# Two chained cross-attention layers on eight cores: helpers cut into halves and quarters, and every engine's program written out as one straight sequence

## The chip, the cores and the metric

The kernel runs on the eight cores of one Trainium2 chip. The batch of 64 is split evenly: each core runs the same program on 8 batch elements and no core waits for another. The metric is the device time of the slowest core in microseconds (us), lower being better.

## What is computed

Two transformer blocks follow one another on `x` (64 x 128 x 128), with a context of 77 rows of 128 features per batch element. Both have 16 heads of 64 features. Cut to what matters (the norms' weights, masks and biases are all applied):

```python
def layer0(x, ctx):                      # grouped-query: 4 key/value heads
    q = rope(rmsnorm(x) @ Wq);  k = rope(rmsnorm(ctx) @ Wk);  v = rmsnorm(ctx) @ Wv
    h = x + softmax(q @ k.T / 8 + mask) @ v @ Wo
    n = rmsnorm(h)
    return h + (silu(n @ Wgate) * (n @ Wup)) @ Wdown

def layer1(x, ctx):                      # content + relative position + segment
    q = x @ Wq;  k = ctx @ Wk;  v = ctx @ Wv;  r = pos @ Wr
    s = (q + cb) @ k.T + rel_shift((q + pb) @ r.T) + segment((q + sb) @ se.T)
    f = layernorm(softmax(s / 8 - 1e30 * mask) @ v @ Wo + x)
    return layernorm(relu(f @ W1 + b1) @ W2 + b2 + f)
```

## The kernel before, in words

The program is written in Bass by hand: five engine programs (TensorE, ScalarE, VectorE, GpSimd, SyncE) that meet only at semaphores. Each engine runs its instructions strictly in the order in which they stand, so an instruction that waits holds up all that stand behind it on its engine.

One batch element is one unit of work, 128 queries on the 128 partitions. For an element of the first block TensorE projects queries and keys (`project`, `project_kv`, L85 to L87, three products of split parts each), VectorE and GpSimd apply the rotary embedding (`rope_sin` L1083 and L1084, `rope` L1095, `rope_cos` L1379, `rope_keys` L1390 to L1394), TensorE transposes the queries (`transpose_q` L412), makes scores (`scores0` L422), VectorE adds the mask and takes row maxima (`mask_max` L1062, L1065), ScalarE takes exponentials (`exps` L821, one instruction per head), VectorE sums, inverts and scales (`normalise` L1071, L1073, L1075), TensorE transposes the probabilities (`transpose_probs` L433), ScalarE copies them out (`evict_probs` L773), TensorE weighs the values (L439), and `project_out0` (L451) follows. The MLP of the block is `transpose_normed0` (L457), `gate_and_up` (L465), `silu` on VectorE (L1100, L1104) and `down0` (L476, L477). The second block has the same shape with `project_q1` (L496, copied out by `evict_q1` L1173), `scores1` (L545), `add_max` (L1197, L1201), `weigh_values1` (L568), `project_out1` (L577), `transpose_normed1` (L585), `up1` (L594) and `down1` (L606). The probabilities `P`, their transposes `PT` and the table `T` exist once and serve both blocks. The rotated queries lie in the memory of `T` and so carry its name in the rows.

The position scores are made for four elements at a time by eight calls of `positions` (L513). Each piece fills two PSUM banks, which ScalarE (L888) and VectorE (L1180) copy to `ev`; SyncE stores them to a scratch in HBM and reads them back shifted as `BD`. GpSimd adds a mask table to `BD` (`masked_positions` L1444), and VectorE adds both to `T` (`add_positions` L1186). The mask table itself is made by `mask_table` (L1426) and `mask_table_again` (L1430) on GpSimd.

What sets the order is a software pipeline with fixed steps. On each engine a loop calls, for every step `t`, one function `step0(t)` for the first block and `step1(t - 9)` for the second. `step0(t)` works on the attention of element `t`, the queries of `t + 1` and `t + 2`, and the MLP of `t - 1` and `t - 2`. Within a step the order is the same for all `t`, apart from conditions for the steps in which the eight position pieces lie (`BD_STEPS`). On TensorE `pieces_out` and `layer_out` keep a tally of what was written to the shared PSUM banks 3 to 5 and wait for all of it to be copied out. The whole is one loop:

```python
            for step in range(FIRST_STEP, END_STEP):
                if step == LAG - 2:
                    rows_and_segments(-1)
                step0(step)
                step1(step - LAG)
```

Of the kernel before, what the change touches and what calls it, by code (L numbers as in the profile page):

```python
# [21 lines left out]
CC = NH // 2  # L22
# [85 lines left out]
def build(nc, d, out):  # L108
    with ExitStack() as ctx:
# [21 lines left out]
        def part(tile, first, shape):  # L131
# [63 lines left out]
                       "p_normed pv_ready at_out wo_ready xp_ready sq2_ready mean2_ready rstd2_ready hn_ready hnt_ready "   # L195
                       "hnt_out gate_ready up_ready tanh_ready silu_ready ht_ready down_ready x1t_out")
        g = sems("pr", "head_ready small_ready zeroed r_ready rb_out pb_out pb_cols dseb_ready w_ready w_out dw_out wc_out w_stored w_skewed "
                       "wm_ready qw_scaled vw_high vw_split key_ready key_out seg_ready nm_ready")
        e = sems("l1", "q_ready q_out bd_ready bd_out_act bd_out_dve dd_ready ds_ready t_seg bd_masked t_ready v_ready v_out "
                       "s_ready s_added s_max p_ready pt_ready pt_out sum_ready sum_inv p_normed pv_ready at_out wo_ready "  # L200
                       "y_ready stat1 var1 rstd1 nrm1 z1_ready zb_ready zt_ready zt_out h_ready ht_out down_ready w_ready "
# [101 lines left out]
        def _(pe):  # L303

            issued = {"r": 0, "w": 0, "key": 0, "q": 0, "bd": 0}
            reached = {}

            def reach(name, sem, value):

                if value > reached.get(name, 0):  # L310
                    pe.wait_ge(sem, value)
                    reached[name] = value

            def pieces_out():

                reach("rb_out", g["rb_out"], issued["r"])
                reach("pb_out", g["pb_out"], issued["r"])
                reach("w_out", g["w_out"], issued["w"])
                reach("key_out", g["key_out"], issued["key"])
                reach("q_out", e["q_out"], issued["q"])  # L320
                reach("bd_out_act", e["bd_out_act"], issued["bd"])
                reach("bd_out_dve", e["bd_out_dve"], issued["bd"])

            def layer_out(step):

                reach("ht_ready", a["ht_ready"], upto_last(step - 1))
                reach("xp_ready", a["xp_ready"], upto_last(step))
                reach("hnt_out", a["hnt_out"], upto_last(step - 1))
                if step >= LAG:
                    reach("x1t_out", a["x1t_out"], B)  # L330
                    reach("y_ready", e["y_ready"], step - LAG)

            def project_relative(c2s):
                pe.wait_ge(w_in["relative"], 16 * len(LOADS["relative"]))
                for c2 in c2s:
                    bank = 3 + c2 % 3

                    at_least(pe, g["rb_out"], c2 - 2)
                    at_least(pe, g["pb_out"], c2 - 2)
                    for k in range(2):  # L340
                        c = 2 * c2 + k
                        mm = nc.tensor.matmul(ps[:, bank, k * J:(k + 1) * J], t["wr1"][:, c * 128:(c + 1) * 128], t["pos"][:, :],
                                              start=True, stop=True)
                    mm.then_inc(g["r_ready"], 1)
                    issued["r"] += 1

            def project_keys(pair, pieces, banks):

                if 0 in pieces:
                    pe.wait_ge(w_in["projections"], 16 * len(LOADS["projections"]))  # L350
                for j in pieces:
                    at_least(pe, g["key_out"], KEY_PIECES * pair + j - 1)
                    for k in range(2):
                        c = 2 * j + k
                        mm = nc.tensor.matmul(ps[:, banks[j % 2], k * 2 * C:(k + 1) * 2 * C], t["wk1"][:, c * 128:(c + 1) * 128],  # L355
                                              ctxT[:, 2 * pair:2 * pair + 2, :].rearrange("h b c -> h (b c)"), start=True, stop=True)
                    mm.then_inc(g["key_ready"], 1)
                    issued["key"] += 1

            def position_biases(c2s, first):  # L360

                pe.wait_ge(g["pb_cols"], 1)
                pe.wait_ge(g["dseb_ready"], 1)
                for c2 in c2s:
                    pe.wait_ge(g["pb_out"], c2 + 1)
                    at_least(pe, g["w_out"], 2 * c2)
                    for k in range(2):
                        for u in range(2):
                            mm = nc.tensor.matmul(ps[:, first + u, k * JW:(k + 1) * JW], ones[half(u), :], PB[half(u), 2 * c2 + k, :],
                                                  start=True, stop=True)  # L370
                    mm.then_inc(g["w_ready"], 1)
                    issued["w"] += 2

            def segment_weights():

                pe.wait_ge(g["dseb_ready"], 1)
                pe.wait_ge(w_in["projections"], 16 * len(LOADS["projections"]))
                for c in range(CC):
                    nc.tensor.matmul(ps[:, 2, 256 + 2 * c:256 + 2 * c + 2], t["wqT"][:, c, :], dseB[:, c, :], start=True, stop=True)
# [1186 lines left out]
```

## Time and profile before

| what | us |
|---|---|
| median of 3 runs | 348.77 (348.49 to 350.15) |
| the profiled execution | 349.07 |
| its span on the slowest core (core 4) | 347.2 |
| spans of the eight cores | 344.3 to 347.2 |
| busy: VectorE | 242.0 (70%) |
| busy: ScalarE | 213.4 (61%) |
| busy: GpSimd | 131.0 (38%) |

The span runs from the first to the last instruction of a core; 1.87 us of the profiled execution lie outside it. A row of the timeline gives start, duration, engine, line and operation, the tile written and read, and in brackets how long the engine had been idle just before, with what ended the wait. `PE` is TensorE, `DVE` VectorE, `ACT` ScalarE, `POOL` GpSimd. `PEclk` is the granted TensorE clock as a share of full speed (2.4 GHz).

### The profile page before, as it was taken

To read this page: it belongs to the slowest core of one execution; us is meant where nothing else is said; L and a number is where in the kernel's file an instruction comes from. 1 tells how busy PE (TensorE), PEld (TensorE's weight loads), DVE (VectorE), ACT (ScalarE), POOL (GpSimd) and SP (SyncE) were. 2 spreads that over 40 slices of the span, in tenths; PEclk is the share of its full clock that TensorE was granted. 3 is DMA by queue.
4 is the path that set the end of the run, shared out by engine and by line. 5 is a ranking of instruction groups with operands and counts; after the bars stand their busy time and mean duration, and the time that the engine had idled before them with its cause. 6 is when DMAs were issued, how large, how long until landed. Compare 5 with 4: busy or idle time off the path is not lost.

```text
span 347.2 us, 6056 instructions; the slowest of 8 cores (344.3 to 347.2 us)
## 1 busy us (share of the span) xinstructions
PE 295.6 (85%) x2048; PEld 256.9 (74%) x2048; DVE 242.0 (70%) x440; ACT 213.4 (61%) x594; POOL 131.0 (38%) x115
## 2 busy tenths in 40 slices
PE   0886988989898989859788997999998989898873
PEld 0675766858596969559685997888898879797863
DVE  3797397686888888876614878573765784868654
ACT  3488797887858585921624135654778577674841
POOL 0627044271818182830006306051242644445031
PEclk9987698999999999969899898999999999999998
DMA  7996010101026100000635300222450303000000
GB/s 160 279 309 153 0 32 2 32 0 32 3 84 166 46 1 9 0 8 28 268 133 185 100 3 0 102 102 116 192 202 2 107 3 110 0 9 9 3 8 25
DMA packets 14934, 26.23 MB, mean 76 GB/s; under 512 B 5507, under 2 KB 10680, under 8 KB 14776
## 3 DMA queue, kind: packets, MB, share of 16 engines
q1 hardware_dynamic: 14904, 25.84, 23.3%
q8 instruction: 17, 0.28, 0.3%
q14 instruction: 13, 0.11, 0.1%
HBM read 16.54 MB, written 9.29 MB: 74 GB/s over the span
## 4 chain that ended last, share of the span: by engine, by line
PE 57%; DVE 18%; ACT 14%; issue 7%; DMA 1%; SPq 1%; POOL 1%; DVEq 0%; POOLq 0%; ACTq 0%
PE ps L545 9%; ACT P L821 8%; PE ps L513 6%; PE ps L422 5%; PE ps L465 5%; PE ps L568 4%; PE ps L496 4%; PE ps L433 4%; DVE RS L1071 3%; PE ps L355 3%; DVE P L1075 2%; PE ps L476 2%; PE ps L85 2%; DVE QB L1083 2%; DVE T L1095 2%
## 5 line engine op out<-in xcount | busy, mean ns | idle before, releaser
L821 ACT ACTIVATE P<-P,MX 128x77 f32<-128x77 f32 x256 | 67.5, 355 | 0.7 <-DVE MX L1201 0.7
L433 PE MATMUL ps<-ident,P 128*77 128x128 f32 x256 | 35.9, 286 | 15.4 <-DVE P L1075 15.2
L773 ACT COPY PT<-ps 77x512 f32<-77x512 f32 x64 | 34.0, 587 | 18.4 <-PE ps L433 18.4
L433 PEld LDWEIGHTS ps<-ident,P 128*77 128x77 f32 x256 | 29.3, 152 | 19.4 <-DVE P L1075 18.8
L1438 POOL TENSOR_TENSOR T<-segf,DS 128x1232 f32<-128x1232 f32 x8 | 18.1, 2266 | 60.8 <-DVE QT L1211 60.8
L1071 DVE TENSOR_REDUCE RS<-P 128x8 f32<-128x616 f32 x32 | 25.3, 791 | 20.1 <-ACT P L821 20.0
L1075 DVE TENSOR_TENSOR P<-P,RS 128x616 f32<-128x616 f32 x32 | 30.7, 958 | 1.1
L782 ACT COPY AT<-ps 128x512 f32<-128x512 f32 x32 | 18.7, 588 | 19.5 <-PE ps L568 13.2
L1197 DVE TENSOR_TENSOR P<-ps,T 128x616 f32<-128x616 f32 x16 | 12.7, 796 | 23.8 <-PE ps L545 23.8
L1448 POOL TENSOR_TENSOR rs<-ve,halfneg 128x1 f32<-128x1 f32 x16 | 13.9, 881 | 33.4 <-DVE ve L1237 33.4
L1379 POOL TENSOR_TENSOR T<-QE,rope_q 128x1024 f32<-128x1024 f32 x7 | 19.2, 2742 | 11.2 <-ACT QE L830 11.2
L1444 POOL TENSOR_TENSOR BD<-BD,WM 128x1232 f32<-128x1232 f32 x8 | 21.4, 2675 | 2.2 <-DMA BD<-bd_scratch 2.2
L1414 POOL TENSOR_TENSOR rs<-ms,halfneg 128x1 f32<-128x1 f32 x8 | 4.8, 602 | 46.1 <-DVE ms L1118 46.1
L888 ACT COPY ev<-ps 128x432 f32<-128x432 f32 x16 | 8.2, 520 | 21.4 <-PE ps L513 21.4
L1062 DVE TENSOR_TENSOR P<-ps,MK 128x616 f32<-128x616 f32 x16 | 12.7, 796 | 12.1 <-PE ps L422 12.0
L422 PE MATMUL ps<-KT,QT 128*128 128x154 f32 x128 | 20.5, 314 | 0.8 <-ACT KT L790 0.8
L412 PEld LDWEIGHTS ps<-ident,T 128*128 128x128 f32 x64 | 8.8, 168 | 15.4 <-DVE T L1095 13.8
L422 PEld LDWEIGHTS ps<-KT,QT 128*128 128x128 f32 x128 | 19.0, 205 | 1.4 <-ACT KT L790 1.2
L412 PE MATMUL ps<-ident,T 128*128 128x128 f32 x64 | 11.1, 330 | 8.2 <-DVE T L1095 8.2
L496 PE MATMUL ps<-x1T,wq 128*128 128x128 f32 x128 | 17.4, 294 | 0.9 <-DVE HT L1104 0.9
L465 PE MATMUL ps<-HNT,wgu 128*128 128x128 f32 x128 | 17.3, 293 | 0.8 <-ACT x1T L800 0.4
L465 PEld LDWEIGHTS ps<-HNT,wgu 128*128 128x128 f32 x128 | 16.8, 207 | 1.6 <-issue 0.6
(157 smaller groups left out, 758.1 us busy)
## 6 DMA issues: line engine op xcount, KB each, us to landing
bd_scratch<-ev SPq DMA_DIRECT2D x32, 216.0 KB, 2.6
BD<-bd_scratch SPq DMA_DIRECT2D x8, 848.5 KB, 5.7
w_scratch<-BD SPq DMA_DIRECT2D x1, 1648.0 KB, 7.3
wo<-in_wo_dram SPq DMA_DIRECT2D x2, 512.0 KB, 7.5
WM<-w_scratch SPq DMA_DIRECT2D x1, 616.0 KB, 5.6
P<-in_wq_dram SPq DMA_DIRECT2D x2, 256.0 KB, 4.8
XT<-in_xT_dram SPq DMA_DIRECT2D x8, 64.0 KB
XC<-in_x_dram SPq DMA_DIRECT2D x8, 64.0 KB
```

The source lines that it names most:

```text
L412: mm = nc.tensor.transpose(ps[:, 6 + k, (c % 4) * S:(c % 4 + 1) * S], QA[:, 2 * c:2 * c + 2, :].rearrange("q u d -> q (u d)"), ident[:, :])
L422: mm = nc.tensor.matmul(ps[:, S_BANKS[2 * k + i // 2], (i % 2) * 2 * C:(i % 2 + 1) * 2 * C], QT0[:, 4 * k + i, :], KT0[:, k, :, :].rearran ...
L433: mm = nc.tensor.transpose(ps[0:C, S_BANKS[n], (slot % 4) * S:(slot % 4 + 1) * S], P[:, slot, :], ident[:, :])
L465: mm = nc.tensor.matmul(ps[:, 3 + k // FC, k % FC * S:(k % FC + 1) * S], wgu[:, k * 128:(k + 1) * 128], HNT[:, :], start=True, stop=True)
L496: mm = nc.tensor.matmul(ps[:, banks[k], i * S:(i + 1) * S], t["wq1"][:, c * 128:(c + 1) * 128], x1T[:, b, :], start=True, stop=True)
L513: mm = nc.tensor.matmul(ps[:, banks[i // 2], (i % 2) * 2 * CW:(i % 2 + 1) * 2 * CW], QT1[group][:, 4 * k + i, GS * tile:GS * (tile + 1), : ...
L545: mm = nc.tensor.matmul(ps[:, S_BANKS[2 * k + i // 2], (i % 2) * 2 * C:(i % 2 + 1) * 2 * C], QT1[f // GB][:, 4 * k + i, :, f % GB], KT1[:, ...
L773: nc.scalar.copy(PT[:, 4 * n:4 * n + 4, :], ps[0:C, S_BANKS[n], :].rearrange("c (n q) -> c n q", n=4)).then_inc(s["pt_out"], 1)
L821: last = nc.scalar.activation(P[:, n, :], P[:, n, :], ACT.Exp, bias=MX[:, n:n + 1])
L1071: nc.vector.tensor_reduce(RS[:, h], P[:, h, :], AX.X, ALU.add).then_inc(s["sum_ready"], 1)
L1075: nc.vector.tensor_tensor(P[:, h, :], P[:, h, :], bcast_last(RS[:, h], C), ALU.mult).then_inc(s["p_normed"], 1)
L1444: nc.gpsimd.tensor_tensor(BD[p][:, :, 0:C], BD[p][:, :, 0:C], WM[:, :, :], ALU.add).then_inc(e["bd_masked"], 1)
```

## The change

Every engine's loop over steps, with `step0`, `step1`, `pieces_out` and `layer_out`, is gone. In its place stands one straight list of calls per engine, 8 elements long, in an order that is not the same for any two elements. So that calls can stand apart, the helpers are cut: `project_out0` and `project_out1` become `project_out` with two halves of four matrices, `gate_and_up` becomes `gate` and `up0`, `project`, `project_q1` and the keys go by halves or pieces, `transpose_probs` and `exps` by quarters (`exps` signals four times per element, where it signalled twice), `normalise` becomes `sums` and `weigh`, `silu` becomes `gate_times` and `up_times`, `norms` becomes `statistics`, `variance`, `centre` and `normed`. Waits that a helper carried for the reuse of a buffer or bank now stand as lines of their own in the list where they are needed. The arithmetic, tiles, banks and DMAs stay, SyncE's program is the same, and each engine issues as many instructions as before (VectorE 442, ScalarE 596, GpSimd 119).

```diff
-            def project_out0(m):
-                pe.wait_ge(a["at_out"], 2 * (m + 1))
-                at_least(pe, a["hnt_out"], m)
-                if m > 0:
-                    pieces_out()
...
+            def project_out(m, part, s):
+
+                pe.wait_ge(s["at_out"], 2 * m + part + 1)
+                for c in range(4 * part, 4 * part + 4):
+                    mm = nc.tensor.matmul(ps[:, 5 if s is a else 4, 0:H], AT[:, c, :], (wo0 if s is a else t["wo1"])[:, c, :],
+                                          start=(c == 0), stop=(c == CC - 1))
+                mm.then_inc(s["wo_part"], 1)
...
-            def exps(f, k, s):
-                act.wait_ge(s["s_max"], 2 * f + k + 1)
+            def exps(f, q, s):
+                act.wait_ge(s["s_max"], 2 * f + q // 2 + 1)
                 MX = MX0 if s is a else MX1
-                for n in range(8 * k, 8 * k + 8):
+                for n in range(4 * q, 4 * q + 4):
                     last = nc.scalar.activation(P[:, n, :], P[:, n, :], ACT.Exp, bias=MX[:, n:n + 1])
                 last.then_inc(s["p_ready"], 1)
...
+            def sums(f, k, s):
+                h, RS = slice(8 * k, 8 * k + 8), (RS0 if s is a else RS1)
+                dve.wait_ge(s["p_ready"], 4 * f + 2 * k + 2)
...
+            transpose_q(7, 0)
+            weigh_values0(6, 1)
+            pe.wait_ge(e["bd_out_dve"], 1)
+            pe.wait_ge(e["bd_out_act"], 1)
+            positions(2, (4, 5))
...
```

On VectorE, around the first eight position pieces (copied from `ps` to `ev`) and the softmax of the last element of the first block (mask into `P`, maxima `MX0`, sums `RS0`), the list before is:

```order
L1062 TENSOR_TENSOR P<-ps,MK1 128x616
L1065 TENSOR_REDUCE MX0<-P 128x8
L1180 COPY ev<-ps 128x432 x4
L1071 TENSOR_REDUCE RS0<-P 128x8
L1073 RECIPROCAL RS0<-RS0 128x8
L1075 TENSOR_TENSOR P<-P,RS0 128x616
L1180 COPY ev<-ps 128x432 x2
```

and now, from the first mask of that element on:

```order
L1504 TENSOR_TENSOR P<-ps,MK1 128x616
L1654 COPY ev<-ps 128x432
L1510 TENSOR_REDUCE MX0<-P 128x8
L1654 COPY ev<-ps 128x432
L1504 TENSOR_TENSOR P<-ps,MK1 128x616
L1510 TENSOR_REDUCE MX0<-P 128x8
L1515 TENSOR_REDUCE RS0<-P 128x8
L1517 RECIPROCAL RS0<-RS0 128x8
L1522 TENSOR_TENSOR P<-P,RS0 128x616
L1654 COPY ev<-ps 128x432 x2
```

The fifth and sixth piece moved ahead of the sums and the scaling; the first four now stand ahead of the mask.

On GpSimd, at the last element's rotary product (`T` from `QE`) and the two passes over the mask table `WM`, the list before is:

```order
L1379 TENSOR_TENSOR T<-QE,rope_q 128x1024
L1390 TENSOR_TENSOR KA<-KS,rope_k 77x256
L1391 TENSOR_TENSOR KR<-KS,rope_k 77x4x32
L1392 TENSOR_TENSOR KR<-KS,rope_k 77x4x32
L1394 TENSOR_TENSOR KA<-KA,KR 77x256
L1430 TENSOR_TENSOR WM<-WM,cmask 128x1232
```

and now:

```order
L2086 TENSOR_TENSOR KA<-KA,KR 77x256
L2115 TENSOR_TENSOR WM<-WM,WC 128x1232
L2071 TENSOR_TENSOR T<-QE,rope_q 128x1024
L2103 TENSOR_TENSOR rs2<-ms2,halfneg 128x1
L2119 TENSOR_TENSOR WM<-WM,cmask 128x1232
```

The second pass stands behind an `rs2` (the rsqrt of the MLP norm) that needs element 5's MLP input, and the first pass moved to just ahead of the rotary product.

On TensorE, between the two halves of a second-block element's probability transposes (L433 before, L380 now), the list of a late step before is:

```order
L433 MATMUL ps<-ident,P 77x128 x8
L606 MATMUL ps<-w2,HT 128x128 x4
L433 MATMUL ps<-ident,P 77x128 x8
```

and now, for element 5:

```order
L380 MATMUL ps<-ident,P 77x128 x8
L85 MATMUL ps<-wq_low,ctxT_part_high 77x512
L86 MATMUL ps<-wq_high,ctxT_part_low 77x512
L87 MATMUL ps<-wq_high,ctxT_part_high 77x512
L492 MATMUL ps<-HNT,w1 128x128 x4
L451 MATMUL ps<-ident,x1T 128x128
L380 MATMUL ps<-ident,P 77x128 x8
```

The gap between the halves holds half a value projection, `up1` and one transpose where it held `down1`.

## Rows read from the trace of the kernel before

**Rows 1.** The page: TensorE's busy time, and the chain that ended last.

```profile
PE 295.6 (85%) x2048; PEld 256.9 (74%) x2048; DVE 242.0 (70%) x440; ACT 213.4 (61%) x594; POOL 131.0 (38%) x115
PE 57%; DVE 18%; ACT 14%; issue 7%; DMA 1%; SPq 1%; POOL 1%; DVEq 0%; POOLq 0%; ACTq 0%
```

**Rows 2.** Busy time by stretch: stretch, length, PE, PEld, DVE, ACT, POOL, PEclk, DMA, GB/s.

```profile
106.30:124.00 17.70, 16.09 (x121) 13.61 (x120) 15.12 (x25) 12.32 (x36) 9.13 (x9) 1.00 0.28 68
...
141.70:181.20 39.50, 30.76 (x178) 27.39 (x176) 24.60 (x33) 16.41 (x42) 8.55 (x7) 0.87 0.23 92
...
250.90:266.20 15.30, 15.27 (x123) 14.29 (x123) 9.57 (x20) 11.75 (x33) 3.64 (x3) 1.00 0.35 122
...
326.90:347.20 20.30, 11.54 (x106) 10.21 (x106) 10.38 (x39) 6.94 (x21) 4.22 (x8) 0.92 0.05 14
```

**Rows 3.** The timeline: the last element's rotary add, then the same in an earlier step.

```profile
146.99 4.16 DVE L1095 TENSOR_TENSOR T<-T,QB 128x1024 f32<-128x1024 f32 x1
147.49 2.57 POOL L1430 TENSOR_TENSOR WM<-WM,cmask 128x1232 f32<-128x1232 f32 x1
151.20 1.97 PE L412 MATMUL ps<-ident,T 128*128 128x128 f32 x8 [4.35 <-DVE T L1095]
153.22 3.42 PE L496 MATMUL ps<-x1T,wq 128*128 128x128 f32 x16
...
92.51 1.36 DVE L1095 TENSOR_TENSOR T<-T,QB 128x1024 f32<-128x1024 f32 x1
93.93 1.09 PE L412 MATMUL ps<-ident,T 128*128 128x128 f32 x8 [0.43 <-DVE T L1095]
95.44 2.05 PE L496 MATMUL ps<-x1T,wq 128*128 128x128 f32 x16 [0.29 <-DVE HT L1104]
```

**Rows 4.** The timeline of TensorE: the first eight position pieces and what follows.

```profile
158.57 9.15 PE L513 MATMUL ps<-RB,QT1a 128*128 128x216 f32 x48
169.92 4.80 PE L513 MATMUL ps<-RB,QT1a 128*128 128x216 f32 x16 [2.20 <-DVE ev L1180]
175.52 0.30 PE L457 MATMUL ps<-ident,HN 128*128 128x128 f32 x1 [0.79 <-DVE ev L1180]
```

**Rows 5.** The timeline of TensorE between the blocks.

```profile
189.47 0.30 PE L457 MATMUL ps<-ident,HN 128*128 128x128 f32 x1 [1.30 <-DVE QT1b L1173]
190.12 3.62 PE L465 MATMUL ps<-HNT,wgu 128*128 128x128 f32 x16 [0.36 <-ACT HNT L810]
...
200.70 1.95 PE L465 MATMUL ps<-HNT,wgu 128*128 128x128 f32 x16
...
213.86 1.68 PE L433 MATMUL ps<-ident,P 128*77 128x128 f32 x8 [1.97 <-DVE P L1075]
```

**Rows 6.** The timeline of TensorE: second halves of the probability transposes, second block.

```profile
269.45 1.10 PE L433 MATMUL ps<-ident,P 128*77 128x128 f32 x8 [1.29 <-DVE P L1075]
...
315.51 1.10 PE L433 MATMUL ps<-ident,P 128*77 128x128 f32 x8 [1.29 <-DVE P L1075]
...
329.89 1.10 PE L433 MATMUL ps<-ident,P 128*77 128x128 f32 x8 [1.01 <-DVE P L1075]
```

**Rows 7.** The timeline: the first two elements' softmax, and a scaling in a later step.

```profile
32.01 1.99 PE L433 MATMUL ps<-ident,P 128*77 128x128 f32 x8 [2.44 <-DVE P L1075]
...
48.04 2.83 DVE L1075 TENSOR_TENSOR P<-P,RS 128x616 f32<-128x616 f32 x1
...
89.68 0.80 DVE L1075 TENSOR_TENSOR P<-P,RS 128x616 f32<-128x616 f32 x1
```

**Rows 8.** The timeline, the softmax of a middle element of the first block.

```profile
88.61 0.80 DVE L1071 TENSOR_REDUCE RS<-P 128x8 f32<-128x616 f32 x1 [1.28 <-ACT P L821]
90.53 1.10 PE L433 MATMUL ps<-ident,P 128*77 128x128 f32 x8 [0.87 <-DVE P L1075]
```

**Rows 9.** The timeline of TensorE in the last element.

```profile
331.32 1.97 PE L568 MATMUL ps<-PT,QB 77*64 77x128 f32 x32 [0.33 <-ACT PT L773]
...
333.96 2.05 PE L577 MATMUL ps<-wo,AT 128*128 128x128 f32 x16 [0.42 <-ACT AT L782]
```

More of the change, by code:

```diff
@@ L347, in project_keys @@
[L347 to L372, printed above, removed]
+            def project_relative(c2):
+                pe.wait_ge(w_in["relative"], 16 * len(LOADS["relative"]))
+                for k in range(2):
+                    c = 2 * c2 + k
+                    mm = nc.tensor.matmul(ps[:, 3 + c2 % 3, k * J:(k + 1) * J], t["wr1"][:, c * 128:(c + 1) * 128], t["pos"][:, :],
+                                          start=True, stop=True)
+                mm.then_inc(g["r_ready"], 1)
@@ new lines, in project_keys @@
+            def project_keys(pair, j, bank):
+                if pair == 0 and j == 0:
+                    pe.wait_ge(w_in["projections"], 16 * len(LOADS["projections"]))
+                for k in range(2):
+                    c = 2 * j + k
+                    mm = nc.tensor.matmul(ps[:, bank, k * 2 * C:(k + 1) * 2 * C], t["wk1"][:, c * 128:(c + 1) * 128],
+                                          ctxT[:, 2 * pair:2 * pair + 2, :].rearrange("h b c -> h (b c)"), start=True, stop=True)
+                mm.then_inc(g["key_ready"], 1)
@@ new lines, in _ @@
+            down0(1)
+            pe.wait_ge(a["x1t_out"], 2)
+            gate(2)
+            transpose_probs(4, 0, a)
+            transpose_probs(4, 1, a)
+            project_out(3, 1, a)
+            weigh_values0(4, 0)
+            transpose_probs(4, 2, a)
+            transpose_probs(4, 3, a)
+            transpose_k(5)
+            up0(2)
+            weigh_values0(4, 1)
+            pe.wait_ge(a["kt_out"], 6)
+            project_kv(6)
+            transpose_q(5, 0)
+            transpose_q(5, 1)
@@ new lines, in _ @@
+            pe.wait_ge(a["ht_ready"], 3)
+            project_q1(1, 0, 4)
+            scores0(5, 0)
+            project_q1(1, 1, 5)
+            scores0(5, 1)
+            down0(2)
+            pe.wait_ge(a["s_masked"], 11)
+            project(6, 0)
+            pe.wait_ge(e["q_out"], 4)
+            transpose_normed0(3)
+            transpose_k(6)
+            project(6, 1)
+            gate(3)
+            project_out(4, 0, a)
+            project_out(4, 1, a)
+            pe.wait_ge(a["q_out"], 13)
@@ new lines, in _ @@
+            transpose_q(6, 1)
+            down0(3)
+            pe.wait_ge(e["q_out"], 6)
+            transpose_normed0(4)
+            pe.wait_ge(a["at_out"], 12)
+            scores0(6, 0)
+            scores0(6, 1)
+            gate(4)
+            pe.wait_ge(a["s_masked"], 13)
+            project(7, 0)
+            up0(4)
+            project_out(5, 0, a)
+            project_out(5, 1, a)
+            pe.wait_ge(a["q_out"], 15)
+            transpose_probs(6, 0, a)
+            transpose_k(7)
@@ L885, in evict_positions @@
+            def evict_positions(n, bank):
                 act.wait_ge(e["bd_ready"], n + 1)
```

2249 lines of the change are left out of this document (1461 added, 788 removed).

## The prediction

> **What bounds the kernel now.** I read the page first, then the chain that ended last, then busy time by stretch, then the timeline wherever TensorE stood still. TensorE is busy 85% of the span and holds 57% of the chain, VectorE 18% [rows 1]; DMA holds 1%. So the time is TensorE's work plus its holes, and a new order can only move the holes: no instruction is added or taken away. The stretches show where the holes are [rows 2]. In a middle step of the first block (17.70 us) TensorE is busy 16.09, VectorE 15.12: two engines near their limit. In the step of the second block from 250.90 it is busy 15.27 of 15.30, nothing to gain. In the stretch from 141.70, with the first position pieces, it is busy only 30.76 of 39.50, at a mean granted clock of 0.87, so its work there was also slower than need be. The last stretch is busy 11.54 of 20.30, most of it one element's chain with nothing left to put beside it. The sum below is made against the profiled execution's 349.07, which is 0.30 above the median of the runs, 348.77.
>
> **The change, part by part.**
>
> *Last rotary add, first block.* The add took 4.16 us where it takes 1.36 in another step, because GpSimd's second pass over the mask table (2.57) was running; TensorE stood 4.35 for it [rows 3]. After that hole the granted clock was at its lower level, 1.2 GHz: eight transposes took 1.97 against 1.09, the query projection 3.42 against 2.05, so 0.88 + 1.37 = 2.25 more. In the new list the second pass waits behind an rsqrt that needs the next MLP input, so it can't be in flight at the add, and two position pieces stand ahead of the transposes that wait for it. Gone: 4.35 + 2.25 = 6.60.
>
> The Trainium skill (SBUF — State Buffer, section Who interferes with whom) says that a VectorE instruction with two SBUF inputs and a GpSimd instruction that reads SBUF exclude each other for their whole length, issue order deciding. The trace agrees with 4.16 against 1.36. By that rule the new order is safe only where VectorE comes first, which is the slower rival below.
>
> *Position pieces.* Pieces 4 and 5 were copied out by VectorE only after it had summed and scaled half the softmax: TensorE stood 2.20, then 0.79 for the last copy, and 16 matmuls at the lower clock took 4.80 against 9.15 / 3 = 3.05 [rows 4]. That is 2.20 + 0.79 + 1.75 = 4.74. In the new list both copies stand ahead of the sums, and transposes and scores stand between the pieces, so each copy has a matmul group to hide behind. If a copy were late again, the cost is what stands here. Gone: 4.74.
>
> *What I charge this stretch.* GpSimd's first pass and last rotary product now come just when VectorE scales element 6's probabilities. One collision on the path costs 2.83 - 0.80 = 2.03 [rows 7]. I charge one: the stretch gives 6.60 + 4.74 - 2.03 = 9.31.
>
> *Between the blocks.* The transpose of the normed MLP input shares a bank with the second-block queries and waited 1.30 for VectorE to copy them out, then 0.36; gate and up after it took 3.62 at the lower clock against 1.95, so 1.67 more [rows 5]. In the new list this transpose stands ahead of the query projection, not behind it. Gone: 1.30 + 0.36 + 1.67 = 3.33. Later TensorE stood 1.97 for the second half of the first second-block softmax; half a query projection (about 1.95 / 2, priced like gate and up, which are also 16 passes) now fills that gap, another 0.97. Together 4.30.
>
> *Second-block steps.* Four times TensorE stood 1.29 and once 1.01 between the halves of the probability transposes, 6.17 in all [rows 6]; only `down1` lay between. Now other work lies there, but the exponentials that are waited for still queue on ScalarE behind copies and `relu`, and VectorE takes LayerNorm pieces ahead of its sums. Bounds: nothing, or all 6.17. I take half, 3.09, because the filling roughly matches one hole and the queue ahead of the sums grows.
>
> *First two elements.* TensorE stood 2.44 for the second half of element 0's softmax, and element 1's scaling took 2.83 against 0.80 beside GpSimd's rotary product [rows 7]. Now a second-block weight product and a key piece lie between the quarters; I count 1.0 of the 2.44, since the fourth quarter of the exponentials also moved back. The scaling now stands ahead of the rotary product, whose input is copied out later: 2.03. Together 3.03, between 0 and 4.47.
>
> *Middle steps of the first block.* TensorE's holes are 0.87 [rows 8], 0.43 and 0.29 [rows 3], 1.59 a step. But VectorE is busy 15.12 of 17.70 and already waits 1.28 a step for exponentials [rows 8], and in the new ScalarE list a query copy, a key and value copy and an `x1` copy stand between the exponentials of the second half. So the hole can close or VectorE can wait twice: over four steps from 4 x 1.59 = 6.4 gained to 4 x 1.28 = 5.1 lost. I take 0, in the middle, as VectorE has no room for either to win clearly.
>
> *Last element.* `project_out` by halves can start when half the attention is copied: 0.33 + 0.42 = 0.75 [rows 9]. The rest of that chain keeps its order. The 133 instructions that newly carry a wait (61 on TensorE, 26 on VectorE, 46 on ScalarE) I cost at nothing: nearly all the waits stand for a bank or buffer that was copied out earlier, and where that copy is late I have counted the hole.
>
> **Sum.** 9.31 + 4.30 + 3.09 + 3.03 + 0 + 0.75 = 20.48. 349.07 - 20.48 = 328.6 us.
>
> **Rivals.**
>
> *VectorE becomes the bound.* For it: 15.12 busy of 17.70, and more work is queued ahead of its sums. Against it: in the second block it is busy 9.57 of 15.30 [rows 2]. Then the position holes stay (4.74), the second-block steps give nothing (3.09), and two middle steps wait once more (2 x 1.28 = 2.56): 328.6 + 10.4 = 339.0.
>
> *Every hole is filled.* For it: the holes are short and the work beside them plentiful. Then the second block gives the other 3.09, the middle steps 6.4, and no collision is paid (2.03): 328.6 - 11.5 = 317.1.
>
> *The path moves off TensorE.* The position scores go through HBM before the second block can start; if that transfer, not TensorE, ends the middle of the program, the gains of 9.31 and 4.30 are waited away, and with them half of the rest, (3.09 + 3.03 + 0.75) / 2 = 3.4: 328.6 + 17.0 = 345.6. The page's 1% of DMA in the chain speaks against it. A weaker form, in which all is given back, is no change: 349.
>
> *Slower: VectorE meets GpSimd.* The place is the scaling of the probabilities, 16 halves in the second block, against GpSimd's products over all heads; the price 2.03 each on the path [rows 7]. Ten collisions more than now eat the gain (20.48 / 2.03 = 10.1); all 16 give 349.07 - 20.48 + 16 x 2.03 = 361.1. For it: the new list no longer repeats, so a good meeting in one step says nothing of the next. Against it: TensorE's other work hides part of each, and most scalings follow right behind the small copy that lets GpSimd's product start, so VectorE comes first.
>
> **How the numbers follow.** The forecast has 0.51, VectorE as bound 0.23, all holes filled 0.12, the path off TensorE or no change 0.07 (0.02 of it at 345.6, 0.05 at no change), the collisions 0.07. Half a per cent, 1.7 us, is about what a measurement of this kernel tells from no change. Faster: 0.51 + 0.23 + 0.12 + 0.02 = 0.88; same 0.05; slower 0.07. The range runs from 316, just under the case with all holes filled, to 345, which takes in VectorE as bound with two or three collisions more (339.0 + 3 x 2.03 = 345.1) and leaves out no change and slower (0.12) and a little at either end.
>
> **What would show it.** Right: the stretch from element 6's probability transposes to the end of the eight pieces and the `down0`, gate and output products behind them takes about 30 us, not 39.50; the 4.35 and 2.20 holes are gone; the granted clock there is near 1.00; TensorE's share of the span rises from 85% to about 90%. The middle steps keep their 17.7, the second-block steps lose about half a hole each. Wrong: scalings or rotary adds of over 2 us on VectorE beside a long GpSimd product, with TensorE waiting for them; VectorE over 95% busy in the middle steps; or `T` waiting for `BD` from HBM.

## The result, and the profile after

The changed kernel takes 331.17 us, the median of 4 runs (329.96 to 332.12), against 348.91 for the kernel before beside it: a ratio of 0.948, 95% interval 0.944 to 0.953. The profiled execution took 331.85 and its slowest core, core 3, 330.1. A median further down can hold an execution in which one die of the chip ran slower at a lower clock; the ratios leave such executions out.

The page of the changed kernel, TensorE's busy time and the chain that ended last, against [rows 1]:

```profile
PE 292.6 (89%) x2048; PEld 254.3 (77%) x2048; DVE 231.7 (70%) x440; ACT 213.6 (65%) x594; POOL 117.4 (36%) x115
PE 70%; DVE 12%; ACT 10%; issue 4%; DMA 1%; POOL 1%; SPq 1%; POOLq 0%; DVEq 0%; ACTq 0%
```

TensorE's idle time fell from 347.2 - 295.6 = 51.6 us to 330.1 - 292.6 = 37.5, and VectorE and ScalarE lost share of the chain to it. The view of busy time by stretch, core 3, columns as in [rows 2]:

```profile
108.41:125.78 17.37, 17.03 (x131) 14.55 (x130) 15.23 (x27) 12.45 (x36) 7.03 (x12) 1.00 0.32 106
...
143.03:171.50 28.47, 27.89 (x188) 25.31 (x189) 21.30 (x35) 17.69 (x46) 5.92 (x3) 1.00 0.32 128
171.50:195.95 24.45, 24.01 (x171) 21.18 (x170) 17.64 (x31) 9.96 (x30) 13.29 (x7) 0.96 0.29 108
...
263.74:283.45 19.71, 17.33 (x123) 15.55 (x124) 13.77 (x26) 15.15 (x45) 6.98 (x5) 0.91 0.14 49
...
311.18:330.10 18.92, 11.13 (x108) 10.04 (x106) 9.76 (x37) 7.30 (x21) 4.32 (x8) 0.89 0.06 18
```

The second row is the one to see: it covers the work of the 39.50 us of [rows 2] and the first eight probability transposes of the last element besides, has 188 matmuls for 178, and takes 28.47 with 0.58 of idle time at full clock. The fourth is the new weak place. The timeline of TensorE on core 3 shows what is left:

```profile
29.19 1.11 PE L380 MATMUL ps<-ident,P 128*77 128x128 f32 x4 [2.88 <-ACT QE L1071]
...
68.30 0.33 PE L401 MATMUL ps<-ident,HN 128*128 128x128 f32 x1 [1.57 <-ACT KT L1084]
69.17 0.66 PE L380 MATMUL ps<-ident,P 128*77 128x128 f32 x4 [0.54 <-DVE P L1522]
69.66 1.69 PE L408 MATMUL ps<-HNT,wgu 128*128 128x128 f32 x8
...
165.41 1.10 PE L380 MATMUL ps<-ident,P 128*77 128x128 f32 x8 [0.58 <-DVE P L1522]
...
263.74 1.33 PE L380 MATMUL ps<-ident,P 128*77 128x128 f32 x8 [1.41 <-DVE P L1522]
...
283.28 0.33 PE L485 MATMUL ps<-ident,HN 128*128 128x128 f32 x1 [1.38 <-DVE QT L1682]
```

The holes of [rows 3] and [rows 4] are gone (165.41 is the next wait after the pieces), and of those of [rows 5] 0.40 is left, at 195.95. The hole of 2.44 in [rows 7] is not: it is 2.88 now. At 68.30 stands a new one, for a key copy that ScalarE does behind eight exponentials, and eight gate matmuls behind it take 1.69 us at the lower clock, where eight others at 168.68 take 1.06.

The last two holes are collisions, in the same timeline for VectorE and GpSimd on core 3:

```profile
257.90 5.13 POOL L2131 TENSOR_TENSOR BD<-BD,WM 128x1232 f32<-128x1232 f32 x2
...
260.45 3.23 DVE L1522 TENSOR_TENSOR P<-P,RS 128x616 f32<-128x616 f32 x1
...
279.58 2.59 POOL L2131 TENSOR_TENSOR BD<-BD,WM 128x1232 f32<-128x1232 f32 x1 [3.37 <-DMA BD<-bd_scratch]
...
280.27 2.56 DVE L1522 TENSOR_TENSOR P<-P,RS 128x616 f32<-128x616 f32 x1
```

and the first of them again on core 0, the fastest:

```profile
255.66 5.78 POOL L2131 TENSOR_TENSOR BD<-BD,WM 128x1232 f32<-128x1232 f32 x2
...
258.20 0.80 DVE L1522 TENSOR_TENSOR P<-P,RS 128x616 f32<-128x616 f32 x1
```

On all eight cores this scaling starts 2.54 or 2.55 us after GpSimd's first pass, just where the second begins (257.90 + 5.13 / 2 = 260.47 on core 3). On four cores it took 3.23, held for 3.23 - 0.80 = 2.43 of the second pass; on the other four it took 0.80, and the two passes 5.78 - 5.13 = 0.65 longer. The Trainium skill (SBUF — State Buffer, section Who interferes with whom) says that such a pair excludes each other and that issue order decides. The exclusion agrees: on every core one was held for most of the length of the other; which of them was issued first lies below what these rows resolve. The eight cores make a small experiment of their own:

| core | scalings of element 4 and 5 over 1.9 us | span, us |
|---|---|---|
| 0 | none | 323.3 |
| 1, 4, 5, 7 | one (2.74; 2.81; 3.23; 2.21) | 325.5, 326.9, 325.4, 324.1 |
| 2, 3, 6 | both (3.23 and 2.56 to 2.63) | 327.9, 330.1, 328.8 |

Since all cores run one program, it is useful to see where the time lies on average. The start of the first probability transpose of an element, averaged over the eight cores, and the mean span:

| kernel | block 1, element 6 | element 7 | block 2, element 0 | end |
|---|---|---|---|---|
| before | 141.0 | 179.1 | 208.6 | 345.7 |
| changed | 141.7 | 164.0 | 194.2 | 326.5 |
| changed, mask adds held (second version below) | 142.2 | 164.6 | 194.6 | 324.8 |

The first six elements gained nothing (0.7 us later), elements 6 and 7 with the step into the second block gained 67.6 - 52.5 = 15.1, the second block 137.1 - 132.3 = 4.8.

### The profile page after: what moved, and what is told of

Same layout as the page of the kernel before. It is cut to its first block, busy times and chain, and to the rows that moved or that the text cites. A ratio compares the mean times of both kernels' runs of the same rounds, so it can differ in the third digit from the quotient of the medians.

```text
span 330.1 us, 5762 instructions; the slowest of 8 cores (323.3 to 330.1 us)
## 1 busy us (share of the span) xinstructions
PE 292.6 (89%) x2048; PEld 254.3 (77%) x2048; DVE 231.7 (70%) x440; ACT 213.6 (65%) x594; POOL 117.4 (36%) x115
## 4 chain that ended last, share of the span: by engine, by line
PE 70%; DVE 12%; ACT 10%; issue 4%; DMA 1%; POOL 1%; SPq 1%; POOLq 0%; DVEq 0%; ACTq 0%
PE ps L463 9%; PE ps L380 8%; PE ps L443 6%; PE ps L395 6%; ACT P L1064 5%; PE ps L479 5%; PE ps L433 5%; PE ps L387 5%; PE ps L373 3%; PE ps L365 3%; DVE MX L1510 2%; DVE P L1522 2%; PE ps L492 2%; PE ps L85 2%; PE ps L318 2%
## 5 line engine op out<-in xcount | busy, mean ns | idle before, releaser
L1020 ACT COPY PT<-ps 77x512 f32<-77x512 f32 x64 | 35.4, 585 | 24.3 <-PE ps L380 24.2
L380 PE MATMUL ps<-ident,P 128*77 128x128 f32 x256 | 37.8, 287 | 8.5 <-DVE P L1522 4.7
L380 PEld LDWEIGHTS ps<-ident,P 128*77 128x77 f32 x256 | 30.5, 154 | 15.1 <-DVE P L1522 8.5
L2125 POOL TENSOR_TENSOR T<-segf,DS 128x1232 f32<-128x1232 f32 x8 | 19.8, 2478 | 41.7 <-DVE DS L1673 39.1
L395 PE MATMUL ps<-wo,AT 128*128 128x128 f32 x256 | 33.3, 277 | 0.0
L395 PEld LDWEIGHTS ps<-wo,AT 128*128 128x128 f32 x256 | 31.5, 194 | 0.8 <-issue 0.2
L1024 ACT COPY AT<-ps 128x512 f32<-128x512 f32 x32 | 18.8, 589 | 14.7 <-PE ps L479 10.6
L1510 DVE TENSOR_REDUCE MX<-P 128x8 f32<-128x616 f32 x32 | 25.3, 792 | 0.8
L2071 POOL TENSOR_TENSOR T<-QE,rope_q 128x1024 f32<-128x1024 f32 x7 | 17.6, 2508 | 17.9 <-ACT QE L1071 17.9
L2135 POOL TENSOR_TENSOR rs<-ve,halfneg 128x1 f32<-128x1 f32 x16 | 10.0, 633 | 32.2 <-DVE ve L1698 25.1
L387 PE MATMUL ps<-PT,VA 77*64 77x512 f32 x64 | 18.2, 646 | 1.2 <-ACT PT L1020 1.2
L433 PEld LDWEIGHTS ps<-x1T,wq 128*128 128x128 f32 x128 | 15.8, 196 | 2.7 <-DVE HT L1550 1.7
L433 PE MATMUL ps<-x1T,wq 128*128 128x128 f32 x128 | 17.0, 283 | 0.7 <-DVE HT L1550 0.7
```

The costliest lines, as they stand in the source:

```text
L380: mm = nc.tensor.transpose(ps[0:C, S_BANKS[n], (slot % 4) * S:(slot % 4 + 1) * S], P[:, slot, :], ident[:, :])
L387: mm = nc.tensor.matmul(ps[half(u), k, :], VA0[m % 2][:, 2 * k + u, :], PT[:, 8 * k + u:8 * k + 8:2, :], start=True, stop=True)
L395: mm = nc.tensor.matmul(ps[:, 5 if s is a else 4, 0:H], AT[:, c, :], (wo0 if s is a else t["wo1"])[:, c, :], start=(c == 0), stop=(c == CC ...
L433: mm = nc.tensor.matmul(ps[:, bank, i * S:(i + 1) * S], t["wq1"][:, c * 128:(c + 1) * 128], x1T[:, b, :], start=True, stop=True)
L1020: nc.scalar.copy(PT[:, 4 * n:4 * n + 4, :], ps[0:C, S_BANKS[n], :].rearrange("c (n q) -> c n q", n=4)).then_inc(s["pt_out"], 1)
L1510: nc.vector.tensor_reduce(MX[:, 8 * k:8 * k + 8], P[:, 8 * k:8 * k + 8, :], AX.X, ALU.max, negate=True).then_inc(s["s_max"], 1)
```

## Experiments

Times are medians; each ratio is to runs of the kernel before on the same chip. In the diffs `-` and `+` are lines of an engine's list.

**One edit at a time, put into the kernel before.** The second mask pass one step later:

```diff
-                if t_ == 5:
+                if t_ == 6:
                     mask_table_again()
```

> Kernel before, with the second pass over the mask table moved one step later on GpSimd (behind the rsqrt of element 5's MLP), nothing else. Theory (the prediction's term): the rotary add takes 1.4 us instead of 4.16, TensorE's 4.35 us hole shrinks to about 0.4 as in the other steps and the 2.25 us of lower clock behind it go: 348.9 - 6.2 = 342.7. Rival: TensorE only comes sooner to the position pieces, whose copies wait for the softmax on VectorE, which comes sooner by 2.8 alone: 348.9 - 2.8 = 346.

Measured 346.90, ratio 0.9945 (0.9923 to 0.9967): about 1.9 us, nearer the rival's 2.8 than the theory's 6.2. TensorE's timeline on core 2, and the busy time by stretch for 6 us from that row on:

```profile
148.23 1.97 PE L412 MATMUL ps<-ident,T 128*128 128x128 f32 x8 [1.82 <-DVE T L1095]
```

```profile
148.23:154.23 6.00, 6.00 (x28) 6.00 (x29) 3.39 (x8) 2.03 (x5) 3.10 (x2) 0.50 0.04 11
```

The hole shrank by 2.53, the length that the add lost, and 1.82 stayed: VectorE itself reaches the add later than TensorE the transposes. The clock still fell to 1.2 GHz.

The copies of the position pieces earlier on VectorE:

```diff
-                for n in tiles[0:4]:
+                for n in tiles[0:6]:
                     evict_positions(n, BD_BANKS[n % 2])
                 if active(t_ + 1):
                     normalise(t_ + 1, 0, a, RS0)
-                for n in tiles[4:6]:
+                for n in tiles[6:8]:
                     evict_positions(n, BD_BANKS[n % 2])
                 if active(t_ + 1):
                     normalise(t_ + 1, 1, a, RS0)
-                for n in tiles[6:8]:
-                    evict_positions(n, BD_BANKS[n % 2])
```

> Kernel before, with VectorE's copies of position pieces 4 and 5 ahead of the first softmax half and of pieces 6 and 7 ahead of the second, nothing else. Theory (the prediction's term): the holes of 2.20 and 0.79 us and 1.75 us of lower clock go: 348.9 - 4.7 = 344.2. Rival: the softmax, now behind the copies, is late instead, and TensorE waits for it after the pieces: gain under 2 us, 347 or more.

Measured 346.92, ratio 0.9949 (0.9927 to 0.9971): about 1.8 us, the rival's size. It was not the softmax that took the rest, though. TensorE on core 0, and the last of these places in the kernel before:

```profile
167.25 3.16 PE L513 MATMUL ps<-RB,QT1a 128*128 128x216 f32 x16 [0.57 <-DVE ev L1180]
...
191.94 1.94 PE L476 MATMUL ps<-HT,wd 128*128 128x128 f32 x8 [2.31 <-DVE HT L1104]
```

```profile
195.80 1.16 PE L476 MATMUL ps<-HT,wd 128*128 128x128 f32 x8 [0.21 <-DVE HT L1104]
```

The hole at the pieces shrank from 2.20 to 0.57, and 2.31 instead of 0.21 opened further on, at `down0` between the blocks (0.31 to 2.31 over the eight cores). Its input stands on VectorE behind the add of the positions (L1186), which takes 3.81 us there. Both edits together:

> Kernel before, with both the second mask pass later and the copies of pieces 4 to 7 ahead of the softmax halves. Alone these gave about 1.9 and 1.8 us by the ratios (0.9945 and 0.9949) where the prediction counted 6.60 and 4.74. Theory (each alone left another hole over 0.5 us in the same stretch, and the lower clock with it): together 348.5 - 3.7 = 344.8 if they only add up; if removing both keeps the clock up, 348.5 - 8 = 340.5 or less. Rival (VectorE's chain holds the end of the stretch): together no more than the better one, 347.

Measured 345.08, ratio 0.9899 (0.9863 to 0.9935), 3.5 us: they only add up. TensorE on core 7:

```profile
148.56 1.97 PE L412 MATMUL ps<-ident,T 128*128 128x128 f32 x8 [1.82 <-DVE T L1095]
...
166.72 3.16 PE L513 MATMUL ps<-RB,QT1a 128*128 128x216 f32 x16 [1.04 <-DVE ev L1180]
170.67 0.31 PE L457 MATMUL ps<-ident,HN 128*128 128x128 f32 x1 [0.79 <-DVE ev L1180]
...
191.76 1.16 PE L476 MATMUL ps<-HT,wd 128*128 128x128 f32 x8 [1.01 <-DVE HT L1104]
```

Two holes are shorter (1.82 for 4.35, 1.04 for 2.20), the third is still 0.79, and the one at `down0` has grown from 0.21 to 1.01 (1.01 to 2.67 over the eight cores). None is gone, so each edit hands part of its gain to the next wait. TensorE still runs all eight pieces in a row here; that this is what keeps the holes open is not shown by these two runs.

**One part at a time, undone in the changed kernel** (331.17, ratio 0.9484). The second mask pass back to where it was:

```diff
             rope_cos(7)
+            mask_table_again()
             rstd_mlp(5)
-            mask_table_again()
```

> Changed kernel, with the second pass over the mask table put back straight behind the last rotary product on GpSimd, ahead of the rsqrt. Theory A (the pass alone made the 4.35 us hole): the rotary add of element 7 takes about 4.1 us again, TensorE waits for it about 2 to 4 us, the clock falls, and the time rises by 3 to 6.6 us, to 334 to 338. Theory B (the two position pieces that now stand ahead of the transposes, some 6 us of TensorE work, cover the late add): the add takes 4.1 us and TensorE waits under 1 us for it; time 331 to 332.

Measured 332.49, ratio 0.9549 (0.9509 to 0.9589): 1.3 us by the medians, 2.3 by the ratios, with intervals that overlap; between the theories. GpSimd, VectorE and TensorE on core 7:

```profile
151.59 3.04 POOL L2119 TENSOR_TENSOR WM<-WM,cmask 128x1232 f32<-128x1232 f32 x1
152.10 3.08 DVE L1530 TENSOR_TENSOR QB<-QE,rope_q 128x512 f32<-128x512 f32 x1
...
156.50 0.66 PE L365 MATMUL ps<-ident,T 128*128 128x128 f32 x4 [1.15 <-DVE T L1541]
```

It is the sine product ahead of the add that is caught now (3.08 for 0.68), and the two pieces cover all but 1.15 us.

TensorE's order there undone, the pass left late:

```diff
             weigh_values0(6, 0)
+            transpose_q(7, 0)
+            weigh_values0(6, 1)
+            transpose_q(7, 1)
             positions(0, (4, 5))
             positions(1, (3, 2))
-            transpose_q(7, 0)
-            weigh_values0(6, 1)
             positions(2, (4, 5))
-            transpose_q(7, 1)
```

> Changed kernel, with the last element's query transposes of the first block put back ahead of the first two position pieces on TensorE; the mask table's second pass stays late. Theory (the pieces ahead are the cover, the pass alone explains 2.5 of the 4.35): TensorE stands 1.5 to 2 us for the rotary add, as in the kernel before with the pass moved (1.82), and the clock falls for some us: 333 to 335. Rival (the pass explained all): the hole is under 0.5 us and the time 331.

Measured 336.51, ratio 0.9629 (0.9601 to 0.9657): 5.1 us by the ratios, more than expected. On core 5 the hole is the expected one:

```profile
151.76 0.92 PE L365 MATMUL ps<-ident,T 128*128 128x128 f32 x4 [1.97 <-DVE T L1542]
```

So taking away the cover by the two pieces costs more than taking back the pass (2.3 by the ratios). VectorE's copies of pieces 4 and 5 back behind the softmax half:

```diff
             mask(7, 0)
-            evict_positions(4, 5)
             row_max(7, 0, a)
-            evict_positions(5, 2)
             mask(7, 1)
             row_max(7, 1, a)
             sums(7, 0, a)
             weigh(7, 0, a)
+            evict_positions(4, 5)
+            evict_positions(5, 2)
```

> Changed kernel, with VectorE's copies of position pieces 4 and 5 put back behind the sums and scaling of the last element's first softmax half. Theory (the prediction's term): TensorE stands about 2 us before piece 6 and runs it at the lower clock: 331.2 + 2 to 4.7 = 333 to 336. Rival (in the kernel before, the same move alone gave 1.8 us, since what was waited for next took the rest): 331.2 + 0 to 1.5, under 332.7.

Measured 337.20, ratio 0.9672 (0.9644 to 0.9699): 6.0 us, theory and more. TensorE on core 6:

```profile
166.32 4.62 PE L443 MATMUL ps<-RB,QT1a 128*128 128x216 f32 x16 [4.01 <-DVE ev L1654]
```

The hole is 4.01 where it was 2.20 before [rows 4], since VectorE now also waits 2.14 for a score half that TensorE does between the pieces. So the 6.0 is the price of two lists that no longer match, not of the prediction's term alone. The transpose between the blocks back behind the query projection:

```diff
-            transpose_normed0(6)
             project_q1(4, 0, 4)
             project_q1(4, 1, 5)
+            transpose_normed0(6)
```

> Changed kernel, with the transpose of element 6's normed MLP input put back behind the query projection of element 4 of the second block, so that it again waits for VectorE to copy the queries out. Theory (the prediction's term): the holes of 1.30 and 0.36 us are back and the clock falls behind them for up to 1.67 us: 331.2 + 1.7 to 3.3 = 332.9 to 334.5. Rival (other work on TensorE, now next in line, hides most of it): 331 to 332.

Measured 336.36, ratio 0.9636 (0.9613 to 0.9658): 5.2 us, above the theory's bound of 3.3. TensorE on core 2:

```profile
178.63 0.33 PE L401 MATMUL ps<-ident,HN 128*128 128x128 f32 x1 [1.19 <-DVE QT1b L1648]
179.96 2.06 PE L408 MATMUL ps<-HNT,wgu 128*128 128x128 f32 x8 [1.00 <-ACT x1T L1046]
```

A second wait of 1.00 opened behind the first, for the copy of `x1`, which in ScalarE's new list stands behind that of this transpose.

The collisions of the second block are still in these four kernels, 8 to 11 scalings over 1.9 us on the eight cores of a profile against 10 in the changed kernel, so they do not explain the differences. By the mean span of the eight cores, over the executions that the ratios use, the four cost 2.5, 4.2, 6.4 and 4.8 us.

**The collisions.** Two waits on GpSimd:

```diff
             masked_positions(5)
+            pool.wait_ge(e["p_normed"], 9)
             masked_positions(6)
...
             residual_bias(3)
+            pool.wait_ge(e["p_normed"], 12)
             masked_positions(7)
```

> Changed kernel, with two waits added on GpSimd: the mask add of element 6 waits until VectorE has scaled the first half of element 4's softmax, that of element 7 until element 5's is scaled. Theory (collisions): in the changed kernel the four cores with spans of 323.3 to 326.9 have none or one scaling of over 2 us in the second block, cores 2, 3 and 6 (327.9 to 330.1) have two; without them the slowest core should take 331.2 - 4.2 to 331.2 - 6.5, so 324.7 to 327, all scalings there under 1.3 us, and the spans of the cores should lie closer together. Rival (the spread of the cores comes from the loads at the start, and the collisions are hidden): no change, 330 to 332. Second rival (the mask adds become late): VectorE waits for the masked positions and the time rises above 332.

Measured 330.83, ratio 0.9492 (0.9458 to 0.9526): no change. No scaling in the second block took over 1.3 us, so the collisions were gone, but the later mask add met another instruction, here on core 1:

```profile
281.77 2.58 POOL L2131 TENSOR_TENSOR BD<-BD,WM 128x1232 f32<-128x1232 f32 x1 [6.71 <-DVE P L1522]
...
281.81 2.68 DVE L1702 SCALAR_TENSOR_TENSOR QT<-QT,mv,rows 128x128 f32<-128x128 f32 x1
...
284.75 0.40 PE L457 MATMUL ps<-DW,x1T 128*128 128x16 f32 x2 [1.53 <-DVE QT L1677]
```

The centring of a LayerNorm, 0.34 elsewhere, took 2.68, and TensorE stood 1.53 for the copy behind it. On all eight cores TensorE stands there, 1.52 to 1.55: one such wait on every core in place of none, one or two. The second try gives that mask add a place where nothing that TensorE waits for is near:

```diff
             residual_bias(3)
-            masked_positions(7)
             rstd1(0, 4)
             segments(6)
+            pool.wait_ge(e["t_ready"], 7)
+            masked_positions(7)
```

> Changed kernel; GpSimd's mask add of element 6 waits, as in the first such run, for the scaling of element 4's first half, but that of element 7 now stands behind the segment product of element 6 and waits until VectorE has added the positions of element 6. In the first such run the two collisions were gone, but the mask add of element 7 met VectorE's centring of a LayerNorm (2.68 us for 0.34), TensorE stood 1.53 us for the row copy behind it and the clock fell for about 5 us. Theory (a collision costs only where a wait of TensorE hangs on the VectorE instruction): nothing hangs there now, no TensorE hole over 1.0 us between 230 and 300 us, slowest core 326 to 327.5 us, ratio to the kernel before 0.935 to 0.941. Rival (each mask add taken away from one place meets another instruction that is waited for): again 329 to 331.

Measured 329.14, ratio 0.9412 (0.9386 to 0.9439). Timed again as the base of two more kernels:

> The second kernel with held mask adds, unchanged, timed once more as the base of the two kernels beside it. Theory: its ratio to the kernel before repeats within its interval, 0.9386 to 0.9439, so 327.5 to 329.5. Rival (its first time was luck, the collisions cost nothing on the median): a ratio at or above that of the changed kernel, 0.948.

Measured 328.63, ratio 0.9413 (0.9387 to 0.9439). Both intervals end at 0.9439, just below the changed kernel's 0.9440 to 0.9528: the collisions were worth about 0.7%, some 2.5 us, and this version beats both kernels. GpSimd on core 6 waits 0.82 us for the scaling, and nobody waits for GpSimd:

```profile
261.60 2.58 POOL L2131 TENSOR_TENSOR BD<-BD,WM 128x1232 f32<-128x1232 f32 x1 [0.82 <-DVE P L1522]
```

**The fill in the second block**, on that version (element 4 shown; in 3 and 5 a values product, and in 5 the residual row, likewise):

```diff
             up1(2)
-            project_keys(3, 0, 5)
             segments_out(5)
-            scores1(5, 0)
-            project_keys(3, 1, 3)
             transpose_probs(4, 2, e)
             transpose_probs(4, 3, e)
+            project_keys(3, 0, 5)
+            scores1(5, 0)
+            project_keys(3, 1, 3)
```

> The second kernel with held mask adds; on TensorE, for elements 3, 4 and 5 of the second block, the work between the halves of the probability transposes is cut back to about what the kernel before had there (one MLP product, and for element 4 the segment row); the values and key products and the score half that stood there move behind the second half. Theory (the prediction's second-block term: the filling closes holes of up to 1.29 us each): holes of 0.5 to 1.5 us return at these three places, and the time rises by 1.5 to 4 us, to 330.5 to 333. Rival (TensorE has slack work everywhere, a hole here is closed again later): within 1 us of its base.

Measured 337.65, ratio 0.9659 (0.9624 to 0.9694): 9.0 us above its base, twice the theory's upper end. The holes are not the ones expected, 0.5 to 1.5 at three places: element 3 has 0.44, element 5 none, and element 4 one of 3.20 on all eight cores, with 1.48 behind it. TensorE on core 5:

```profile
270.79 1.95 PE L380 MATMUL ps<-ident,P 128*77 128x128 f32 x8 [3.20 <-DVE P L1522]
...
277.57 3.61 PE L479 MATMUL ps<-PT,QE 77*64 77x128 f32 x32 [1.48 <-ACT PT L1020]
```

The old order had 1.29 at each such place [rows 6], so this too shows what the fill is worth to the new lists, not the size of the old holes.

**The first block**, on the same version:

```diff
             exps(4, 1, a)
-            exps(4, 2, a)
             evict_x1(1)
+            exps(4, 2, a)
...
+            evict_keys(1, 3, 5)
             exps(2, 0, a)
-            exps(2, 1, a)
             normed(0)
-            evict_keys(1, 3, 5)
-            evict_q(3, 1)
             evict_normed(0)
+            exps(2, 1, a)
+            evict_q(3, 1)
```

with TensorE's fourth key piece, gate and up of that step moved ahead to match.

> The second kernel with held mask adds, with two more edits in the first block. ScalarE copies element 1's x1 out ahead of the third quarter of element 4's exponentials, not behind it (TensorE stood 1.11 us for it). And at element 2: TensorE makes the fourth key piece one projection half earlier, ScalarE copies it out ahead of the exponentials, norms element 0's MLP input between the first two quarters, and TensorE runs gate and up ahead of the first probability transposes (TensorE stood 1.57 + 0.54 us there and ran gate and up at the lower clock, 3.6 for 1.9 us). Theory (these holes lie on the path because ScalarE's copies are queued behind exponentials): both holes fall under 0.7 us, the lower clock behind the second is gone, time 1.7 to 4 us under its base: 325 to 327. Rival (VectorE's softmax is as late as before and the hole only moves): within 1 us of its base.

Measured 331.24, ratio 0.9493 (0.9471 to 0.9516): 2.6 us slower than its base. The theory fell. TensorE on core 2:

```profile
70.91 0.30 PE L401 MATMUL ps<-ident,HN 128*128 128x128 f32 x1 [1.00 <-ACT HN L1050]
...
76.23 0.66 PE L380 MATMUL ps<-ident,P 128*77 128x128 f32 x4 [2.61 <-DVE P L1523]
...
110.30 1.16 PE L408 MATMUL ps<-HNT,wgu 128*128 128x128 f32 x8 [0.36 <-ACT x1T L1046]
111.99 1.10 PE L380 MATMUL ps<-ident,P 128*77 128x128 f32 x8 [0.53 <-DVE P L1523]
```

The holes of 1.57 and 1.11 shrank to 1.00 and 0.36, and what the exponentials lost came back as waits for the softmax, 2.61 for 0.54 and 0.53 for none. With this work, both orders of ScalarE's list leave a hole there.

## Why the prediction was right, and where not

The forecast was 328.6 and 331.17 was measured. The mechanism of the sum, holes on TensorE and the lower clock behind them, is what the traces show shrinking: most in the two parts around the pieces, and not at all at the start. By its steps, from the slowest core of each profile; the four parts add up to 347.2 - 330.1 = 17.1. Of the 4.30 that the prediction gave to the step between the blocks, 0.97 was for a hole at 213.86, which lies in the third part:

| part | predicted | measured |
|---|---|---|
| last element of block 1 and the pieces | 9.31 | 39.50 - 28.47 = 11.03 |
| between the blocks | 3.33 | 29.65 - 24.45 = 5.20 |
| second block with the last element | 3.09 + 0.97 + 0.75 = 4.81 | 136.35 - 134.15 = 2.20 |
| first two elements and middle steps | 3.03 + 0 | 141.70 - 143.03 = -1.33 |

The first two parts gave 3.59 more than predicted and the last two 6.97 less. That the total is as close as it is, 17.10 for 20.48, is partly luck.

*The pieces.* The terms without the charge, 6.60 + 4.74 = 11.34, are near what came; the collision charged there did not happen (the two scalings took 0.80 and 0.79, at 142.01 and 145.16). The reasons were only partly right: the late mask pass matters least (1.3 to 2.3 us when undone), the two pieces ahead of the transposes more (5.1), and VectorE's copies most (6.0). Nor is the 1.75 of lower clock a cost of the order alone: before, the 16 matmuls behind the 2.20 hole took 4.80 to 4.84 on three cores and 3.16 on the other five.

*Between the blocks.* The holes of [rows 5] went as said. Some of the 5.20 is only moved: 24 matmuls fewer lie in the stretch, the last query projection (16) among them, and its idle time fell by 1.42, from 29.65 - 27.79 = 1.86 to 24.45 - 24.01 = 0.44. That the step matters is shown by 5.2 us when undone, though with a second wait that the old order did not have.

*Second block.* On the slowest core it gave 2.20 with the last element, and 2.20 - 1.38 = 0.82 without it, where 3.09 + 0.97 was predicted; on the mean of the cores it gave 4.8 with the last element, just the 4.81 of the sum. So "half of 6.17" had the right size on the mean, for a wrong reason. The fill closed these holes to 0.62 or less where no collision struck (core 0, and all cores of the held version), and on the three slowest cores two collisions, charged to another place, took much of it back (holes of 1.41 and 1.38 on core 3). With the collisions held the mean gain is 137.1 - 130.2 = 6.9. The slower rival was thus real as a mechanism, but it needed ten meetings more than before, and there were no more than before: the kernel before, too, had two scalings beside a GpSimd product in its second block on every core (1.44 to 1.82, and 2.03). TensorE waited 0.28 at most behind those; what was new is that it waited about 1.4 us behind each (core 3).

*Last element.* It gave 20.30 - 18.92 = 1.38 where 0.75 was counted.

*First two elements: the step that failed.* The prediction counted 1.0 for filling the gap between the quarters and 2.03 for a scaling that no longer meets GpSimd. TensorE before, on core 4:

```profile
26.68 1.95 PE L379 MATMUL ps<-dseB,QT1b 128*128 128x2 f32 x16 [0.46 <-ACT VA L838]
28.49 1.08 PE L433 MATMUL ps<-ident,P 128*77 128x128 f32 x8
...
50.72 0.97 PE L369 MATMUL ps<-QT1b,ones 64*128 64x206 f32 x8 [1.44 <-ACT BD L881]
...
56.93 1.74 PE L412 MATMUL ps<-ident,T 128*128 128x128 f32 x8 [1.15 <-DVE T L1095]
```

and now, on core 3, from behind the hole of 2.88 on:

```profile
30.09 3.41 PE L338 MATMUL ps<-dseB,QT1b 128*128 128x2 f32 x16
33.36 1.11 PE L380 MATMUL ps<-ident,P 128*77 128x128 f32 x4
...
56.24 1.10 PE L380 MATMUL ps<-ident,P 128*77 128x128 f32 x8 [1.15 <-DVE P L1522]
```

The gap between the quarters is filled (no wait at 33.36), but with a product that stood ahead of the first transposes before and covered the wait there. The hole only moved: 0.46 + 2.44 = 2.90 before, 2.88 now, ahead of the first quarter, which waits for ScalarE's query copy and VectorE's scaling. The clock behind it was 0.50, 1.2 GHz, from 30 to 38 us, as before from 30 to 40. The 2.03 was saved on VectorE (the scaling takes 0.80), but it was not a wait of TensorE's: behind the long scaling TensorE stood 1.44 for ScalarE and 1.15 for the rotary add, and 1.15 stands there still, now for a scaling. And the new order opened the hole at 68.30. Whether other work could fill the first one was not tried.

*Middle steps.* Zero was about right: from element 2 to element 6 the changed kernel took 73.86 for 71.26, but did 502 matmuls there for 474, with 4.14 us of idle time for 6.45. The matmuls came from the stretch ahead of it, which has 260 for 291, so the 70.44 - 69.17 = 1.27 us that this stretch is shorter are moved work and no gain; its idle time rose from 17.67 to 19.59.

*What would have shown it wrong.* Scalings beside a GpSimd product with TensorE waiting: yes, twice on the slowest core. VectorE over 95% in the middle steps: no, 15.23 of 17.37. `T` waiting for `BD` from HBM: once, on core 3, where GpSimd's mask add at 178.34 waited 2.54 for the DMA and VectorE's add to `T` 1.44 for GpSimd; TensorE had no wait there. Of the signs of being right, TensorE's share rose to 89%, and the stretch of the pieces took 28.47 at a granted clock of 1.00, where about 30 was said; a middle step took 17.37 for 17.7.

## What to carry to other kernels

An order over five engines is worth something only as a matched set: two of its moves gave 1.8 and 1.9 us put alone into the old order, while taking single ones out of the new cost 1.3 to 6.0, and three places of the fill 9.0. So add up the holes to price a whole reordering, but don't read a part's worth from one hole, and ask of work that is to fill a hole which hole it fills now. A long instruction is worth its length only where TensorE waits for it. And where steps no longer repeat, look through every core for two-input VectorE instructions that meet a long GpSimd pass: one wait on the engine with slack fixes it, if its new place is looked at too.

## What was not expected of the hardware

One program differs by 6.8 us between the cores of one profile, and the collisions are only part of it. After the same hole the clock stays low for different times: with the mask pass moved in the kernel before, core 2 had 0.50 for all 6 us after the 1.82 us hole (above), while core 4, after 1.83 us of hole, had 0.72 over its 6 us:

```profile
145.24:151.24 6.00, 5.93 (x36) 5.70 (x37) 4.24 (x8) 2.10 (x5) 3.12 (x2) 0.72 0.04 11
```

Read in stretches of 2 us from 16 us to the end of the span, the sum of length x (1 - granted clock) is 7.9 us on core 0 of the changed kernel and 14.7 on core 3, and their spans differ by 6.8. Over the eight cores its mean is 17.0 before and 10.4 after. By this estimate at most about a third of the mean gain of 345.7 - 326.5 = 19.2 is clock, as time in which TensorE stood idle at the lower clock counts in it too. What makes it last longer on one core than on another after the same hole stays open.
